# Twenty transposed steps an iteration: 8 copied out by VectorE and 12 by ScalarE, in place of every other step each

## The chip, the cores and the metric

One core of a Trainium2 chip runs the whole program. The metric is the device time of one launch in microseconds (us): the median of three runs before the change, and of the runs after it.

## The reference, cut to what matters

The input is 8 sequences of 512 tokens with 128 features. Each goes through a small gated network, an attention block with three branches, and the same network again. All is computed in float32.

```python
x = x + 0.5 * ffn(layernorm(x))
x = x + attn(layernorm(x))
x = x + 0.5 * ffn(layernorm(x))

def _attn(q, k, v, causal):          # 16 heads, 512 queries, 512 keys, head size 96, values of 32
    s = einsum('bhqd,bhkd->bhqk', q, k) / sqrt(96)
    if causal:
        s = where(tril, s, min)
    return einsum('bhqk,bhkd->bhqd', softmax(s), v)

a1 = _attn(q, k1, v1, causal=True)
a2 = _attn(q, ks, vs, causal=False)  # 32 chosen keys
a3 = _attn(q, kw, vw, causal=True)
out = g[:, 0] * a1 + g[:, 1] * a2 + g[:, 2] * a3
```

The two causal branches, a1 and a3, are what the change is about.

## The kernel before, in words

**Iterations and steps.** One iteration handles one sequence and one group of 4 heads: 8 x 4 = 32 iterations. In an iteration the two causal branches (a = 0 and a = 1) of the 4 heads are cut into 20 steps (`STEPS`, lines 33 to 44), ten of each branch. A step fills one PSUM bank with 512 columns of scores. A tile of 128 queries sees 128, 256, 384 or 512 keys, so steps are put together from tiles: step 5j holds two parts, of 128 and 384 columns; 5j+1 one part of 512; 5j+2 two parts of 256, of two heads; 5j+3 one part of 512; 5j+4 two parts of 128 and 384.

**What happens to a step.** TensorE computes the scores into one of three banks (`score_step`, L594, and the mask added by L599 or L602). VectorE takes the row maximum (`max_step`, L1297 and L1302). ScalarE takes the exponential into SBUF and sums it (`exp_step`, L818). VectorE inverts the sums (`invert_step`, L1325). GpSimd multiplies the probabilities by the inverse (`normalise_step`, L1007). TensorE transposes them, four blocks of 128 x 128, into one of two PSUM banks that take turns (`transpose_step`, L615; T_RING = 2). VectorE or ScalarE then copies the bank into the SBUF tensor `probs_t` (`move_step`: L1312 and L1316 on VectorE, L829 and L833 on ScalarE). A step of two parts of different width takes two copy instructions, any other one. When the ten steps of a branch have been copied, TensorE multiplies them with the values (`weighted_values`, L626).

**The order on each engine** is written out by hand: every engine goes through slots n = 0 to 19 of each iteration. In slot n, TensorE does the projections of that slot, the scores of step n and the transposes of step n-4. VectorE copies step n-5 if it is one of its own, then does what else stands in the slot (`extras`), the maximum of step n and the inverse of step n-1. ScalarE copies step n-5 if that is one of its own, takes other results out of PSUM, and then the exponential of step n. GpSimd normalises step n-1. The queues are in order: what waits holds up all behind it on the same engine.

**What waits for a copy.** The transposes of step n need the bank of step n-2 to be copied out (line 611), by whichever engine had that step. The products with the values need the copies of all ten steps of a branch (line 621): branch 0 at the start of slot 16, branch 1 at the start of slot 6 of the next iteration. Two semaphores count the copied steps, one for each engine.

**Besides the steps** the slots carry the work on whole sequences: while the four iterations of one sequence run (g = 0 to 3), the first network and the layer norms of the next sequence are made (`make`), and the last network of the sequence before is finished (`finish`). In slots 12 to 16 of g = 0, for one, VectorE takes the moments of the next sequence (L1077 to L1094), GpSimd the inverse root (L970), and VectorE normalises it (L1100). This repeats in seven of the eight sequences, since the last has no next.

Before the change the odd steps are VectorE's and the even ones ScalarE's:

```python
def vector_moves(n):
    return n % 2 == 1

def moved_by(n):
    return n // 2 + 1
```

Of the kernel before, what the change touches and what calls it, by code (L numbers as in the profile page):

```python
# [43 lines left out]
NS = len(STEPS)  # L44
# [17 lines left out]


def vector_moves(n):
    return n % 2 == 1


def moved_by(n):
    return n // 2 + 1


PAIR = 20 * 128
# [52 lines left out]
def macaron_kernel(nc, x, wr_t, wk_t, wv_t, mu_r, mu_k, w_lat, w_gate, w_imp, g_q, g_kv,  # L125
                   wc, wq, wl, wp, ident_c, mask_c, block_c, iota_c, cosk_c, sink_c,
                   coskr_c, sinkr_c, out):
    with ExitStack() as ctx:
# [3 lines left out]
        def sem(name):  # L132
            return ctx.enter_context(nc.semaphore(name))
# [14 lines left out]
        def keys_of(a, h, k):  # L148

            v = probs_t[:, h * PAIR:(h + 1) * PAIR].rearrange("p (k q) -> p k q", q=128)  # L150
            if a == 0:
                return v[:, 6 * k + 1:5 * k + NT + 1, :]
            return v[:, 6 * k:5 * (NT - 1) + k + 1:5, :]
# [106 lines left out]
        s_ev = {True: sem("s_ev_vector"), False: sem("s_ev_scalar")}  # L260
# [210 lines left out]
        def _(pe):  # L471
# [133 lines left out]
            def transpose_step(now, n):  # L605

                it = now.it
                pe.wait_ge(s_norm, it * NS + n + 1)
                m = n - T_RING
                if m >= 0 or not now.first:  # L610
                    pe.wait_ge(s_ev[vector_moves(m)], it * (NS // 2) + moved_by(m))
                o = t_bank[n % T_RING]
                p = n % P_RING * T
                for k in range(T // 128):
                    m = pe.transpose(o[:, k * 128:(k + 1) * 128], probs[:, p + k * 128:p + (k + 1) * 128], ident[:])  # L615
                m.then_inc(s_t, 1)

            def weighted_values(a, it):

                for d in (True, False):  # L620
                    pe.wait_ge(s_ev[d], it * (NS // 2) + (a + 1) * NS // 4)
                pe.wait_ge((s_v1, s_vw)[a], it + 1)
                v = (v1, vw)[a]
                for k in range(NT):
                    for h in range(HG):
                        m = pe.matmul(o_bank[32 * h:32 * h + 32, k * 128:T],  # L626
                                      v[:, k * 128 + 32 * h:k * 128 + 32 * h + 32], keys_of(a, h, k),
                                      start=False, stop=(a == 1 and k == NT - 1))
                if a == 1:
                    m.then_inc(s_o, 1)  # L630
# [36 lines left out]
            def extras(now, n):  # L667
# [16 lines left out]
                if n == PV_OLD:  # L684
                    if not now.first:
                        weighted_values(1, it - 1)
                    chosen_scores(now)
# [32 lines left out]
                if n == PV_NEW:  # L720
                    weighted_values(0, it)
# [14 lines left out]
            def slots(now, some, scores=True):  # L736
                for n in some:
                    extras(now, n)
                    if scores:
                        score_step(now, n)  # L740
                    if n >= T_LAG or not now.first:
                        transpose_step(now, n - T_LAG)
# [52 lines left out]
            for n in range(T_LAG):  # L795
                transpose_step(END, n - T_LAG)
            weighted_values(1, ITERS - 1)
            project(END, -1)
            for name, count in zip(FIN_UNITS, (20, 8, 0, 6)):
# [5 lines left out]
        def _(act):  # L805
# [116 lines left out]
            def slots(now, some):  # L922
                for n in some:
                    if (n >= EV_LAG or not now.first) and not vector_moves(n - EV_LAG):
                        move_step(now, n - EV_LAG)
                    extras(now, n)
                    exp_step(now, n)
# [33 lines left out]
            for n in range(EV_LAG):  # L961
                if not vector_moves(n - EV_LAG):
                    move_step(now, n - EV_LAG)
# [540 lines left out]
```

## Time and profile before

| | |
|---|---|
| median of 3 runs | 1608.69 us (1607.49 to 1608.79) |
| the profiled execution, its own time | 1609.63 us |
| its span, first to last instruction | 1607.8 us |
| mean granted TensorE clock | 0.995 |
| busy share of the span: TensorE, GpSimd, VectorE, ScalarE | 98%, 83%, 77%, 61% |

The span is the time from the first to the last instruction of the profiled execution; its own time is 1.8 us longer, and stands 0.94 us above the median of the runs. Engines in rows: PE is TensorE (PEld its weight loads), DVE VectorE, ACT ScalarE, POOL GpSimd. A matmul's duration in a row includes the pipeline, so that matmuls overlap; how fast TensorE goes is read from the starts. A wait is written in square brackets behind the row of the instruction that waited, with the releaser.

### The profile page before, as it was taken

Reading aid. Unit: us, or ns where it says so; the run is one execution under the profiler, and the core shown is the slowest. Engines: PE = TensorE matmul, PEld = TensorE weight load, DVE = VectorE, ACT = ScalarE, POOL = GpSimd, SP = SyncE. Lnnn points to the kernel's source line nnn. Section 1 sums busy time; section 2 is a strip of 40 time slices with the busy share of each in tenths; the row PEclk is TensorE's granted clock in tenths of the full one; section 3 lists DMA queues with packets and bytes.
Section 4 is the critical chain, followed back from the end, with each engine's and each line's share of the span. In section 5 each row is a group of like instructions: output and inputs, shape, how many; then the busy total and the mean of one; then the engine's idle time right before and its main releaser. Section 6 shows DMA issues by size and latency. Waiting matters only on the chain.

```text
span 1607.8 us, 31280 instructions
## 1 busy us (share of the span) xinstructions
PE 1579.1 (98%) x10164; PEld 1009.3 (63%) x10164; DVE 1246.1 (77%) x3407; ACT 973.3 (61%) x2936; POOL 1337.0 (83%) x1257
## 2 busy tenths in 40 slices
PE   8999999999999999999999999999999999999997
PEld 3566666666666666666666666666666665666663
DVE  5778877878778787878867888778877878777763
ACT  2466655756656666666666666666665756656663
POOL 1688888889888799888989889888888889889883
PEclk9999999999999999999999999999999999999998
DMA  3422232122322122221222222222232121322220
GB/s 94 109 60 56 53 90 53 49 59 54 86 60 51 52 76 67 56 60 43 76 73 53 58 60 74 58 59 53 53 93 51 52 60 50 89 73 58 64 55 7
DMA packets 78911, 100.31 MB, mean 62 GB/s; under 512 B 19360, under 2 KB 37024, under 8 KB 78752
## 3 DMA queue, kind: packets, MB, share of 16 engines
q1 hardware_dynamic: 77200, 97.36, 22.8%
q8 instruction: 84, 1.38, 0.4%
q10 hardware_dynamic: 1552, 0.95, 0.2%
q14 instruction: 75, 0.61, 0.1%
HBM read 27.99 MB, written 2.10 MB: 19 GB/s over the span
## 4 chain that ended last, share of the span: by engine, by line
PE 70%; DVE 14%; POOL 12%; issue 2%; ACT 1%; DMA 0%; POOLq 0%; DVEq 0%; ACTq 0%
PE bank L594 25%; PE bank L615 12%; PE bank L501 10%; POOL probs L1007 8%; PE bank L497 7%; PE bank L626 7%; DVE negmax L1302 2%; PE bank L599 2%; PE bank L637 2%; DVE probs_t L1316 1%; POOL heads L977 1%; DVE negmax L1297 1%; POOL heads L975 1%; DVE p L1287 1%; PE bank L719 1%
## 5 line engine op out<-in xcount | busy, mean ns | idle before, releaser
L1007 POOL TENSOR_SCALAR probs<-probs,linv 128x256 f32<-128x256 f32 (+3 forms) x1024 | 1121.7, 1108 | 207.8 <-DVE linv L1325 202.2
L818 ACT ACTIVATE probs<-bank,negmax 128x256 f32<-128x256 f32 (+3 forms) x1024 | 534.2, 526 | 500.6 <-DVE negmax L1302 393.3
L594 PE MATMUL bank<-heads 96*128 96x128 f32 (+3 forms) x2048 | 668.2, 438 | 0.2 <-issue 0.2
L1302 DVE TENSOR_REDUCE negmax<-bank 128x1 f32<-128x128 f32 (+2 forms) x768 | 367.1, 505 | 148.6 <-PE bank L602 94.7
L594 PEld LDWEIGHTS bank<-heads 96*128 96x128 f32 x2048 | 318.5, 190 | 165.7 <-issue 137.6
L615 PEld LDWEIGHTS bank<-ident,probs 128*128 128x128 f32 x2560 | 288.4, 141 | 173.6 <-issue 131.2
L615 PE MATMUL bank<-ident,probs 128*128 128x128 f32 x2560 | 386.1, 273 | 9.2 <-ACT probs_t L833 3.0
L818 ACT ACTIVATION_READ_ACCUMULATOR probs<-bank,negmax 128x1 f32 x1024 | 202.6, 198 | 0.0
L1316 DVE COPY probs_t<-bank 128x512 f32<-128x512 f32 (+2 forms) x384 | 179.5, 495 | 2.2 <-PE bank L615 2.2
L833 ACT ACTIVATE probs_t<-bank 128x128 f32<-128x128 f32 (+2 forms) x384 | 159.7, 454 | 1.8 <-PE bank L615 1.8
L1297 DVE TENSOR_REDUCE negmax<-bank 128x2 f32<-128x512 f32 x128 | 87.8, 686 | 57.1 <-PE bank L599 56.9
L599 PE MATMUL bank<-mask_b,ident_b 128*128 128x256 bf16 x384 | 105.5, 275 | 0.0
L1325 DVE RECIPROCAL linv<-lsum 128x2 f32<-128x2 f32 (+1 forms) x640 | 97.7, 153 | 1.8 <-ACT probs L818 1.4
L501 PE MATMUL bank<-xtb,wcw_s 128*128 128x512 f32 x192 | 98.9, 597 | 0.0
L501 PE MATMUL bank<-nqb,wq_s 96*128 96x512 f32 x186 | 95.8, 596 | 1.5 <-DVE p L1287 1.5
L975 POOL TENSOR_TENSOR heads<-heads 128x512 f32<-128x512 f32 x64 | 81.6, 1275 | 8.4 <-DVE heads L1266 8.4
L977 POOL TENSOR_TENSOR heads<-heads 128x512 f32<-128x512 f32 x64 | 87.5, 1366 | 0.0
L626 PE MATMUL bank<-probs_t,vw 128*32 128x512 f32 (+3 forms) x1024 | 77.7, 445 | 0.8 <-DVE probs_t L1316 0.8
L626 PE MATMUL bank<-probs_t,v 128*32 128x512 f32 (+3 forms) x1024 | 75.5, 436 | 0.0
L808 ACT ACTIVATE p2t<-bank 128x512 f32<-128x512 f32 x64 | 38.0, 593 | 46.0 <-PE bank L637 46.0
L602 PEld LDWEIGHTS bank<-mask_b,ident_b 128*128 128x128 bf16 x256 | 24.8, 97 | 61.4 <-issue 61.4
L599 PEld LDWEIGHTS bank<-mask_b,ident_b 128*128 128x128 bf16 x384 | 37.5, 98 | 37.2
(166 smaller groups left out, 1846.2 us busy)
## 6 DMA issues: line engine op xcount, KB each, us to landing
heads<-heads SPq DMA_DIRECT2D x768, 64.0 KB, 2.0
wcs_s<-in_wc SPq DMA_DIRECT2D x32, 256.0 KB, 2.7
wcw_s<-in_wc SPq DMA_DIRECT2D x32, 256.0 KB, 2.7
heads<-k_out SPq DMA_DIRECT2D x128, 64.0 KB, 2.0
wq_s<-in_wq SPq DMA_DIRECT2D x32, 144.0 KB, 2.5
heads<-m_ck SPq DMA_DIRECT2D x32, 128.0 KB, 2.0
x_all<-in_x SPq DMA_DIRECT2D x8, 256.0 KB, 4.2
wp_s<-in_wp SPq DMA_DIRECT2D x32, 64.0 KB, 2.0
```

The source lines that it names most:

```text
L497: m = pe.matmul(o[:, n * 128:(n + 1) * 128], src[:, n * 128:(n + 1) * 128], w, start=True, stop=True)
L501: ended(pe.matmul(begin(now, name, d)[:], w, src, start=True, stop=True), name)
L594: pe.matmul(o[:, at:at + w], qh[:, h * T + qt * 128:h * T + w], (k1h, kwh)[a][:, h * T:h * T + w], start=(at == 0), stop=False)
L599: m = pe.matmul(blocks[:, ends[0]:ends[1] + 1:ends[1] - ends[0], :], ident_b[:], mask_b[:, None, :].broadcast_to([128, 2, 128]), start=Fal ...
L615: m = pe.transpose(o[:, k * 128:(k + 1) * 128], probs[:, p + k * 128:p + (k + 1) * 128], ident[:])
L626: m = pe.matmul(o_bank[32 * h:32 * h + 32, k * 128:T], v[:, k * 128 + 32 * h:k * 128 + 32 * h + 32], keys_of(a, h, k), start=False, stop=( ...
L818: m = act.activation(probs[:, p + at:p + at + w], s_bank[S_BANK[n]][:, at:at + w], ACT.Exp, bias=negmax[:, r:r + 1], accum_out=lsum[:, i:i ...
L833: m = act.activation(place(a, h, 1, qt)[:, 0], src[:, at:at + w].rearrange("p (k q) -> p k q", q=128), ACT.Copy)
L1007: m = pool.tensor_scalar(cols, cols, linv[:, i + j:i + j + 1], None, ALU.mult)
L1297: m = dve.tensor_reduce(negmax[:, r:r + NT + 1:NT], src[:].rearrange("p (j k) -> p j k", j=2), axis=AX.X, op=ALU.max, negate=True)
L1302: m = dve.tensor_reduce(negmax[:, r:r + 1], src[:, at:at + w], axis=AX.X, op=ALU.max, negate=True)
L1316: m = dve.tensor_copy(place(a, h, 1, qt)[:, 0], src[:, at:at + w].rearrange("p (k q) -> p k q", q=128))
```

## The change

Which engine copies a step is decided by the place of the step in a group of five, not by odd and even. Steps 5j+1 and 5j+3 (one part of 512 columns) are VectorE's; steps 5j, 5j+2 and 5j+4 (two parts) are ScalarE's. That is 8 and 12 of 20 in an iteration, where each had 10. Steps 6, 8, 16 and 18 go from ScalarE to VectorE, and steps 5, 7, 9, 15, 17 and 19 from VectorE to ScalarE. The rest is the counting that the two semaphores need.

```diff
 def vector_moves(n):
-    return n % 2 == 1
+
+    return n % 5 in (1, 3)
+
+
+MOVES = {True: 2 * NS // 5, False: 3 * NS // 5}
 
 
 def moved_by(n):
-    return n // 2 + 1
+
+    same = [m for m in range(NS) if vector_moves(m) == vector_moves(n)]
+    return sum(m <= n % NS for m in same) + n // NS * len(same)
@@ transpose_step
                 m = n - T_RING
                 if m >= 0 or not now.first:
-                    pe.wait_ge(s_ev[vector_moves(m)], it * (NS // 2) + moved_by(m))
+                    pe.wait_ge(s_ev[vector_moves(m)], it * MOVES[vector_moves(m)] + moved_by(m))
@@ weighted_values
                 for d in (True, False):
-                    pe.wait_ge(s_ev[d], it * (NS // 2) + (a + 1) * NS // 4)
+                    pe.wait_ge(s_ev[d], it * MOVES[d] + (a + 1) * MOVES[d] // 2)
```

All lines behind the new ones stand six lines lower after the change (L1316 is L1322, L818 is L824, L833 is L839).

How the queues change, at three places of the first iteration and its successor. In the rows, `probs_t<-bank3` or `bank4` is a copy of a transposed step, `negmax` a maximum, `linv<-lsum` an inverse, `probs,lsum` an exponential, `heads<-bank..,cosk` and `sink` the products of the rotary embedding.

VectorE, slots 10 (its end) to 12, before: the copy of step 7 stands ahead of the moments (`m_xin`).

```order
L1302 TENSOR_REDUCE negmax<-bank1 128x1 x2
L1325 RECIPROCAL linv<-lsum 128x2
L1265 TENSOR_TENSOR heads<-bank6,sink 128x512
L1266 TENSOR_TENSOR heads<-bank6,cosk 128x512
L1302 TENSOR_REDUCE negmax<-bank0 128x1
L1325 RECIPROCAL linv<-lsum 128x2
L1312 COPY probs_t<-bank4 128x2x2x128
L1077 TENSOR_SCALAR m_xin<-x_all 128x512
L1080 BN_STATS m_stats<-m_xin 128x6 x4
L1297 TENSOR_REDUCE negmax<-bank2 128x2
L1325 RECIPROCAL linv<-lsum 128x1
```

The same stretch after, with the first row of slot 13: the copy of step 6 comes in front of the products of slot 11, that of step 7 is gone, and that of step 8 follows the inverse of step 11.

```order
L1308 TENSOR_REDUCE negmax<-bank1 128x1 x2
L1331 RECIPROCAL linv<-lsum 128x2
L1322 COPY probs_t<-bank3 128x4x128
L1271 TENSOR_TENSOR heads<-bank6,sink 128x512
L1272 TENSOR_TENSOR heads<-bank6,cosk 128x512
L1308 TENSOR_REDUCE negmax<-bank0 128x1
L1331 RECIPROCAL linv<-lsum 128x2
L1083 TENSOR_SCALAR m_xin<-x_all 128x512
L1086 BN_STATS m_stats<-m_xin 128x6 x4
L1303 TENSOR_REDUCE negmax<-bank2 128x2
L1331 RECIPROCAL linv<-lsum 128x1
L1322 COPY probs_t<-bank3 128x4x128
```

ScalarE, slots 9 (its end) to 13, before: it copies steps 6 and 8, behind the exponentials of steps 10 and 12.

```order
L818 ACTIVATE probs,lsum<-bank2,negmax 128x384
L808 ACTIVATE heads<-bank5 128x512
L818 ACTIVATE probs,lsum<-bank1,negmax 128x128
L818 ACTIVATE probs,lsum<-bank1,negmax 128x384
L833 ACTIVATE probs_t<-bank3 128x4x128
L818 ACTIVATE probs,lsum<-bank0,negmax 128x512
L808 ACTIVATE p2t<-bank5 128x512
L818 ACTIVATE probs,lsum<-bank2,negmax 128x256 x2
L833 ACTIVATE probs_t<-bank3 128x4x128
```

After: it copies steps 5 and 7, behind the exponentials of steps 9 and 11, and nothing in slots 11 and 13.

```order
L824 ACTIVATE probs,lsum<-bank2,negmax 128x384
L839 ACTIVATE probs_t<-bank4 128x128
L839 ACTIVATE probs_t<-bank4 128x3x128
L814 ACTIVATE heads<-bank5 128x512
L824 ACTIVATE probs,lsum<-bank1,negmax 128x128
L824 ACTIVATE probs,lsum<-bank1,negmax 128x384
L824 ACTIVATE probs,lsum<-bank0,negmax 128x512
L835 ACTIVATE probs_t<-bank4 128x2x2x128
L814 ACTIVATE p2t<-bank5 128x512
L824 ACTIVATE probs,lsum<-bank2,negmax 128x256 x2
```

VectorE, from the end of slot 19 to slot 2 of the next iteration, before: it copies steps 15 and 17.

```order
L1325 RECIPROCAL linv<-lsum 128x1
L1316 COPY probs_t<-bank4 128x128
L1316 COPY probs_t<-bank4 128x384
L1257 TENSOR_TENSOR heads<-bank5,cosk 128x512
L1258 TENSOR_TENSOR heads<-bank5,sink 128x512
L1302 TENSOR_REDUCE negmax<-bank0 128x1 x2
L1325 RECIPROCAL linv<-lsum 128x2
L1265 TENSOR_TENSOR heads<-bank6,sink 128x512
L1266 TENSOR_TENSOR heads<-bank6,cosk 128x512
L1302 TENSOR_REDUCE negmax<-bank1 128x1
L1325 RECIPROCAL linv<-lsum 128x2
L1312 COPY probs_t<-bank4 128x2x256
```

After: it copies step 16 alone, in slot 1, in front of that slot's products and of the maximum of step 1.

```order
L1331 RECIPROCAL linv<-lsum 128x1
L1263 TENSOR_TENSOR heads<-bank5,cosk 128x512
L1264 TENSOR_TENSOR heads<-bank5,sink 128x512
L1308 TENSOR_REDUCE negmax<-bank0 128x1 x2
L1331 RECIPROCAL linv<-lsum 128x2
L1322 COPY probs_t<-bank3 128x512
L1271 TENSOR_TENSOR heads<-bank6,sink 128x512
L1272 TENSOR_TENSOR heads<-bank6,cosk 128x512
L1308 TENSOR_REDUCE negmax<-bank1 128x1
L1331 RECIPROCAL linv<-lsum 128x2
```

## Rows read from the trace of the kernel before

**Rows 1.** Page, part 1: busy time of each engine, share, instructions.
```profile
PE 1579.1 (98%) x10164; PEld 1009.3 (63%) x10164; DVE 1246.1 (77%) x3407; ACT 973.3 (61%) x2936; POOL 1337.0 (83%) x1257
```

**Rows 2.** Waits of TensorE: who waited for whom, us in total, times, longest.
```profile
PE bank L615 <- ACT probs_t L833: 3.0, 10, 0.7
...
PE bank L615 <- ACT probs_t L829: 2.4, 7, 0.4
PE bank L615 <- POOL probs L1007: 2.3, 8, 1.1
```

**Rows 3.** Timeline of TensorE, 850 to 872 us: start, us, instruction, times, wait.
```profile
850.77 0.28 PE L599 MATMUL bank<-mask_b,ident_b 128*128 128x256 bf16 x1
851.30 0.63 PE L615 MATMUL bank<-ident,probs 128*128 128x128 f32 x4 [0.26 <-ACT probs_t L833]
...
861.15 0.22 PE L602 MATMUL bank<-mask_b,ident_b 128*128 128x128 bf16 x1
861.72 0.63 PE L615 MATMUL bank<-ident,probs 128*128 128x128 f32 x4 [0.35 <-ACT probs_t L829]
...
869.84 0.28 PE L599 MATMUL bank<-mask_b,ident_b 128*128 128x256 bf16 x1
870.11 0.63 PE L615 MATMUL bank<-ident,probs 128*128 128x128 f32 x4
...
871.61 0.60 PE L615 MATMUL bank<-ident,probs 128*128 128x128 f32 x4
```

**Rows 4.** Groups of instructions by form: busy us, mean ns, idle before.
```profile
L1316 DVE COPY probs_t<-bank 128x512 f32<-128x512 f32 x128 | 85.6, 669 | 0.0
...
L833 ACT ACTIVATE probs_t<-bank 128x512 f32<-128x512 f32 x128 | 76.1, 595 | 1.8 <-PE bank L615 1.8
```

**Rows 5.** The chain that ended last, 842 to 868 us: start, us, what.
```profile
842.28 0.65 DVE probs_t L1316 x2
...
847.22 1.99 POOL probs L1007 x2
...
849.78 1.56 POOL probs L1007
...
857.18 1.01 POOL m_rstd L970
...
865.50 0.11 PE bank L599
...
867.77 0.06 PE bank L602
```

**Rows 6.** Timeline of VectorE, three stretches.
```profile
843.85 0.69 DVE L1335 TENSOR_TENSOR p<-p,linv 128x512 f32<-128x512 f32 x1
...
847.05 0.67 DVE L1312 COPY probs_t<-bank 128x512 f32<-128x512 f32 x1
...
875.02 0.76 DVE L1302 TENSOR_REDUCE negmax<-bank 128x1 f32<-128x128 f32 x2 [0.51 <-PE bank L599]
```

**Rows 7.** Timeline of ScalarE, the exponential of step 1, 870 us.
```profile
870.31 0.69 ACT L818 ACTIVATE probs<-bank,negmax 128x512 f32<-128x512 f32 x1 [0.34 <-DVE negmax L1302]
```

**Rows 8.** Timeline of VectorE and of GpSimd, g = 2, 945 to 951 us.
```profile
945.31 0.69 DVE L1265 TENSOR_TENSOR heads<-bank,sink 128x512 f32<-128x512 f32 x1 [0.47 <-PE bank L501]
...
947.36 3.88 POOL L1007 TENSOR_SCALAR probs<-probs,linv 128x128 f32<-128x128 f32 x3 [0.60 <-DVE linv L1325]
```

**Rows 9.** Timeline of the last iteration, 1558 to 1564 us, four engines.
```profile
1558.07 3.37 POOL L1007 TENSOR_SCALAR probs<-probs,linv 128x256 f32<-128x256 f32 x3 [1.01 <-DVE linv L1325]
...
1560.01 0.60 ACT L818 ACTIVATE probs<-bank,negmax 128x384 f32<-128x384 f32 x1
...
1560.82 0.69 DVE L1335 TENSOR_TENSOR p<-p,linv 128x512 f32<-128x512 f32 x1
...
1560.79 0.60 PE L615 MATMUL bank<-ident,probs 128*128 128x128 f32 x4
...
1563.87 0.63 PE L615 MATMUL bank<-ident,probs 128*128 128x128 f32 x4 [0.67 <-ACT probs_t L833]
```

## The prediction, made before the change was run

> **What bounds the kernel now.** I read the page's busy times first, then the waits of TensorE, then its timeline around the longest of them, and last the chain of waits to see what stands behind a stop. TensorE is busy for 98% of the span, VectorE for 77%, ScalarE for 61%, GpSimd for 83% [rows 1]. So the copies that the change hands round are no bound by their sum: an engine that copies less saves nothing as such. They count only where TensorE stands still for one, or where a copy lies on a chain that ends in such a stop. The waits name three releasers ahead of the transposes: ScalarE's copies at L833, 10 times, at L829, 7 times, and GpSimd's normalisation, 8 times, 2.3 to 3.0 us each in total [rows 2]. The 7 is the number of sequences that have a next one to prepare, so the same place stops once in each of them. The timeline shows where, in the iteration g = 0 of one such sequence, and what a stop really costs, since a wait hidden behind the modelled end of a matmul is not in the sums. From the last score instruction to the first transpose TensorE needs 0.11 us behind the wide mask and 0.06 us behind the narrow one [rows 5]. At 851.30 it took 0.53 us, at 861.72 0.57, at 870.11 0.27 [rows 3]. So it stopped for 0.42, 0.51 and 0.16 us: 1.09 us in each of seven sequences, all for copies by ScalarE, of steps 8, 12 and 16.
>
> The chain says more: from 842 to 861 us it lies on VectorE, then GpSimd, and not on TensorE [rows 5]. TensorE would meet the second stop whenever it came, so the first one costs nothing by itself; taking it away alone makes the second longer.
>
> **What the change does, part by part.**
>
> *Costs of a copy.* One of 512 columns takes 669 ns on VectorE and 595 ns on ScalarE [rows 4]; a pair of 128 and 384 takes about 0.65 us on the chain [rows 5], and I take the same on ScalarE, being near its 0.6. No copy issues a DMA, and none stands in the queues of GpSimd or the DMA issuer; those feel the change only by the inverses that VectorE gives. On ScalarE, 39% idle, a longer copy is covered by its waits for maxima. That cover ends only where a copy is due at once: the places below.
>
> *Place A, g = 0, slots 10 to 16, and slots 0 and 1 behind them.* The copy of step 5, 0.65 us on the chain at 842.28 [rows 5], leaves VectorE, so the inverse of step 9 comes 0.65 earlier. The copy of step 6 comes into slot 11, 0.60 from start to start, so the inverse of step 10 is where it was, less 0.05. The copy of step 7, at 847.05 [rows 6], leaves slot 12, another 0.6, so the inverse of step 11 is some 0.6 earlier. GpSimd had step 10 done at 847.22 + 1.99 = 849.21 and began step 11 at 849.78: it stood for 0.57 us for that inverse [rows 5]. This goes, with the 0.05 above: GpSimd's run, which the chain follows without a gap to the inverse root at 857.18, comes 0.6 earlier. The copy of step 8, new in slot 13, follows that inverse and delays the variance and the inverse of step 12 by 0.6, in front of which 0.6 has been saved; GpSimd is still busy then. Behind the root come VectorE's normalisation, the maximum and exponential of step 16 and ScalarE's copy of step 12, unchanged in order: 861.72 becomes 861.12. TensorE, without its stops, would be there at 861.72 - 0.42 - 0.51 = 860.79, so 0.33 of 0.93 remain: 0.6 us gained. The first stop is gone since step 8 is copied behind the inverse of step 11, and no longer behind ScalarE's exponential of step 12.
>
> The third stop goes too: step 16 is copied in slot 1 by VectorE ahead of that slot's products, not by ScalarE behind the exponential of step 0. That is 0.16. In return step 17 moves to ScalarE, behind the exponential of step 1, which ends near 871.0 [rows 7]; with 0.59 of copy that is 871.6, just when TensorE wants the bank today, 871.61 [rows 3]. TensorE will come 0.76 earlier; the exponential, too, by 0.6 of the chain, 0.65 for the copy of step 15 and less 0.60 for that of step 16: 0.65. I put 0.05 to 0.1 on this new stop and take 0.05. Queued behind this copy are a projection's take and the exponential of step 2; no row of the waits has TensorE waiting for either [rows 2].
>
> A is then 0.6 + 0.16 - 0.05 = 0.7 us; seven times, 4.9 us. Ends: nothing, if the chain does not move and the third stop comes back at step 19, to 7 x 1.09 = 7.6 us, if all three stops go. I take 4.9, because the idle 0.57 stands in the rows.
>
> *Place B, g = 2, slots 10 to 14.* GpSimd runs without a break from 947.36 [rows 8] to the normalisation that TensorE waits for at the 8 stops in the waits [rows 2]. Here VectorE waits for TensorE in slot 11, 0.47 us [rows 8], so the time saved by step 5's copy is not banked, and the copy of step 6, 0.60, fills the wait and the 0.08 by which instructions overlap: 0.05 later, seven times, 0.35 us lost. Ends: nothing to 7 x 0.60 = 4.2.
>
> *Place C, the last iteration.* TensorE waits 0.67 us at 1563.87 for step 6's copy by ScalarE [rows 9]; VectorE has it earlier. But step 5's copy now follows ScalarE's exponential of step 9, which ends at 1560.6, so at 1561.25, where TensorE was at 1560.79 [rows 9]: 0.46 back. I take 0.2 gained, of 0 to 0.67.
>
> *All else.* The other steps that change engine have more room than the 0.7 us by which a copy behind an exponential is later. I cost them at nothing; their cover is the slot and more between a copy and the transposes two steps on.
>
> *Sum.* 4.9 - 0.35 + 0.2 = 4.75 us. The durations are those of the profiled execution, 1609.63 us (span 1607.8), 0.94 above the median of the runs; I take the difference off the median: 1608.69 - 4.75 = 1603.9.
>
> **The rivals.**
>
> *The gain ends at the next wait (no difference).* If GpSimd's run does not come earlier, the second stop swallows the first, and only the third is saved: 7 x 0.16 = 1.1, and with B and C 1.0 us: 1607.7. For it speaks that the chain lies on GpSimd for 11 us and that it is the second busiest engine; against it the idle 0.57. One way to it runs through the multiplication at L1335, which would come 0.65 earlier, while GpSimd is still at step 8. In the last iteration the same instruction runs at 1560.82 inside a run of GpSimd from 1558.07 to 1561.44 and takes 0.69 us [rows 9], as at 843.85 [rows 6]: it is not held up. The Trainium skill, page "SBUF — State Buffer", section "SBUF: two separate sides", has it that a VectorE instruction with two SBUF inputs and a GpSimd instruction that reads SBUF exclude each other, the later one blocked for the whole of the other. By that rule A's 0.6 would be lost again, and the time would be this rival's; this trace disagrees at that row, so I give the way little.
>
> *Slower, by the copy of step 16 in slot 1.* It pushes the maximum of step 1, so the exponential, so ScalarE's copy of step 17, by 0.6. If the 0.65 saved in slot 0 were lost to a wait, that copy would end at 872.2, 0.58 behind today's 871.61, in seven sequences: 4.1 us slower, and with B and C 1608.69 + 4.1 + 0.35 - 0.2 = 1612.9. It decides from the point where the exponential of step 1 ends later than today's 871.0. Against it: VectorE runs behind TensorE there, and its first wait after the normalisation is at 875.02 [rows 6].
>
> *The change does nothing.* The order of the queues shows it made as it says; no chance.
>
> **How the numbers follow.** A measurement of this kernel can tell some 0.2%, 3.2 us, from no change. The forecast, a gain of 3.2 to 8.3 us, gets 0.70; the gain that ends at the next wait 0.22; the slower one 0.08. The range reaches from all stops of A and C gone, 1608.69 - 7.6 - 0.7 = 1600.4, over the second case, up to 1608.5. It leaves out the slower case and a little on either side. Faster 0.70, same 0.22, slower 0.08.
>
> **What would show it.** In the profile after: VectorE's copies are 256 of 512 columns, 171 us; TensorE's waits for L833's line fall from 10 to 4 or fewer, those for L829's stay near 7, at about 0.2 each; GpSimd begins step 11 of g = 0 right behind step 10; the transposes at 870.11 follow the mask by 0.11. Wrong would be a GpSimd that still waits there, a stop before the transposes of step 19 above 0.3 us, or new stops in g = 1 or 3.

## The result, and the profile after

The kernel after takes 1622.56 us, median of 4 runs (1621.64 to 1624.18), beside 1608.74 us (4 runs, 1607.49 to 1610.57) of the kernel before in the same comparison: a ratio of 1.0088, with a 95% interval of 1.0073 to 1.0103. It is slower, by 13.8 us; the prediction was 1603.9. All times and rows here are of executions whose mean granted TensorE clock was 0.99 or more; one execution of kernel 9, at 0.555, took 2717.18 us and is left out.

The launch's start varies by a few microseconds from one execution to the next, so the kernels are compared below by the time from one sequence to the next as well. It is read from the starts of an instruction that runs once a sequence (the sum of the squared latents, L1178 before, L1184 after), as the median of its six intervals behind the first, which agree within 0.04 us in both traces. It is **193.13 us before and 194.68 after**: 1.55 us a sequence, or 10.9 of the 13.8 over the seven that have a next one. The rest lies in the first sequence, the last iterations and the start. A *stop* is, as in the prediction, the time by which a TensorE instruction began later than one usually begins behind the one ahead of it.

Busy times of the page after, to set beside [rows 1]:

```profile
PE 1582.2 (98%) x10164; PEld 1009.9 (62%) x10164; DVE 1211.7 (75%) x3215; ACT 1004.5 (62%) x3128; POOL 1332.3 (82%) x1257
```

VectorE has 34 us less, ScalarE 31 more; at 75% and 62% neither is a bound by its sum. The waits of TensorE after (releaser, us in total, times, longest), beside [rows 2]:

```profile
PE bank L600 <- ACT probs L824: 11.5, 14, 1.5
PE bank L503 <- ACT heads L814: 3.3, 8, 0.4
...
PE bank L621 <- ACT probs_t L839: 2.1, 4, 1.1
...
PE bank L507 <- ACT v L814: 1.4, 7, 0.2
...
PE bank L621 <- POOL probs L1013: 1.0, 2, 0.7
```

The old waits, of the transposes (L621 now), are nearly gone. Three of the rows are new, and none is for a copy: scores (L600) wait for an exponential, 14 times, twice in each of seven sequences; projections (L503 for `heads`, L507 for `v`) wait for ScalarE to take an earlier projection out of its bank, 8 and 7 times. Their stops in one sequence are 1.18 us in g = 0, 0.72 in g = 2, 0.58 and 0.36; with an old 0.35 and 0.19 that is 3.4 us, where the kernel before had 2.0. The difference, 1.4, is most of the 1.55; the rest comes right behind these stops, where TensorE's next instruction starts another 0.07 to 0.10 us later after three of the four.

**The largest stop**, g = 0, scores of step 15. Timeline of TensorE after, beside [rows 3]:

```profile
857.05 0.22 PE L608 MATMUL bank<-mask_b,ident_b 128*128 128x128 bf16 x1
...
861.00 1.14 PE L600 MATMUL bank<-heads 96*128 96x128 f32 x4 [1.01 <-ACT probs L824]
861.98 0.27 PE L605 MATMUL bank<-mask_b,ident_b 128*128 128x256 bf16 x1
862.09 0.60 PE L621 MATMUL bank<-ident,probs 128*128 128x128 f32 x4
```

The transposes follow the mask by 0.11 us, as they should. What is late is the score bank: step 15 takes the bank of step 13, whose exponential began only at 860.17. It waited for the maximum of step 13, on VectorE. ScalarE, then VectorE:

```profile
860.17 0.69 ACT L824 ACTIVATE probs<-bank,negmax 128x512 f32<-128x512 f32 x1 [2.08 <-DVE negmax L1308]
```

```profile
856.47 0.15 DVE L1331 RECIPROCAL linv<-lsum 128x1 f32<-128x1 f32 x1
856.54 0.67 DVE L1322 COPY probs_t<-bank 128x512 f32<-128x512 f32 x1
857.13 0.30 DVE L1092 TENSOR_TENSOR m_mv<-m_stats 128x4 f32<-128x4 f32 x1
...
858.34 1.19 DVE L1100 SCALAR_TENSOR_TENSOR m_var<-m_mv 128x4 f32<-128x4 f32 x1
859.46 0.68 DVE L1308 TENSOR_REDUCE negmax<-bank 128x1 f32<-128x512 f32 x1
```

An instruction of four columns takes 1.19 us. GpSimd at that time:

```profile
854.83 3.46 POOL L1013 TENSOR_SCALAR probs<-probs,linv 128x128 f32<-128x128 f32 x3 [0.63 <-DVE linv L1331]
858.26 1.26 POOL L981 TENSOR_TENSOR heads<-heads 128x512 f32<-128x512 f32 x1
```

Its subtraction of two SBUF operands began 0.08 us earlier and ends at 859.52; the small instruction ends at 859.53. The same place before, TensorE, VectorE, then GpSimd:

```profile
849.40 0.22 PE L602 MATMUL bank<-mask_b,ident_b 128*128 128x128 bf16 x1
...
849.52 0.16 DVE L1325 RECIPROCAL linv<-lsum 128x1 f32<-128x1 f32 x1
849.59 0.15 DVE L1086 TENSOR_TENSOR m_mv<-m_stats 128x4 f32<-128x4 f32 x1
...
850.66 0.16 DVE L1094 SCALAR_TENSOR_TENSOR m_var<-m_mv 128x4 f32<-128x4 f32 x1
850.74 0.68 DVE L1302 TENSOR_REDUCE negmax<-bank 128x1 f32<-128x512 f32 x1
...
851.31 1.28 POOL L975 TENSOR_TENSOR heads<-heads 128x512 f32<-128x512 f32 x1
```

There the variance ended 0.49 us ahead of the subtraction. Set against the mask of step 12 (849.40 before, 857.05 after), the inverse of step 11 is now 0.70 us earlier than before, and GpSimd's subtraction too: the gain that the prediction saw is there. The copy takes 0.59 of it, and the stretch from the first instruction of the variance to the maximum has grown from 1.15 to 2.33, of which the last instruction of the variance has 1.03. So the maximum is 1.07 late: -0.70 + 0.59 + 1.18.

**The same in g = 2**, the scores of step 15 at 962.37. VectorE, then GpSimd:

```profile
957.59 0.67 DVE L1322 COPY probs_t<-bank 128x512 f32<-128x512 f32 x1
958.18 1.07 DVE L1182 TENSOR_TENSOR m_xk<-m_lat 128x512 f32<-128x512 f32 x1
...
960.07 0.78 DVE L1187 TENSOR_SCALAR m_ms<-m_ms 128x4 f32<-128x4 f32 x1
...
960.83 0.68 DVE L1308 TENSOR_REDUCE negmax<-bank 128x1 f32<-128x512 f32 x1
```

```profile
956.22 3.37 POOL L1013 TENSOR_SCALAR probs<-probs,linv 128x128 f32<-128x128 f32 x3 [0.63 <-DVE linv L1331]
959.55 1.26 POOL L981 TENSOR_TENSOR heads<-heads 128x512 f32<-128x512 f32 x1
```

L1187 ends at 960.85, 0.04 us behind the subtraction. The groups of VectorE's instructions (busy us, mean ns) show that this is the rule, not one case: before, `m_var` had a mean of 208 ns and the two others 669 and 170.

```profile
L1100 DVE SCALAR_TENSOR_TENSOR m_var<-m_mv 128x4 f32<-128x4 f32 x25 | 12.3, 493 | 0.9
L1182 DVE TENSOR_TENSOR m_xk<-m_lat 128x512 f32<-128x512 f32 x8 | 8.2, 1025 | 0.0
L1187 DVE TENSOR_SCALAR m_ms<-m_ms 128x4 f32<-128x4 f32 x8 | 5.6, 704 | 0.3
```

**The two smaller stops.** ScalarE and TensorE in slot 2 of g = 2, and in slot 4 of g = 1:

```profile
928.43 0.59 ACT L835 ACTIVATE probs_t<-bank 128x512 f32<-128x512 f32 x1
928.91 0.60 ACT L814 ACTIVATE heads<-bank 128x512 f32<-128x512 f32 x1
...
929.65 1.13 PE L503 MATMUL bank<-wv_s,m_kr 128*128 128x128 f32 x8 [0.41 <-ACT heads L814]
```

```profile
882.12 0.65 ACT L839 ACTIVATE probs_t<-bank 128x128 f32<-128x128 f32 x2
882.64 0.70 ACT L814 ACTIVATE v<-bank,gb 128x512 f32<-128x512 f32 x1
...
883.49 1.10 PE L507 MATMUL bank<-m_xk,wk_s 128*128 128x512 f32 x2 [0.20 <-ACT v L814]
```

The copies of steps 17 and 19, new on ScalarE, stand ahead of the takes of `kw_n` and `v1` (`extras`), and an extra projection of the sequence's networks (`c_v`, `a_k`) wants the bank that these takes empty.

### The profile page after: what moved, and what is told of

It reads as the page before. It is cut to its first block, busy times and chain, and to the rows that moved or that the text cites. A ratio compares the mean times of both kernels' runs of the same rounds, so it can differ in the third digit from the quotient of the medians.

```text
span 1619.8 us, 31280 instructions
## 1 busy us (share of the span) xinstructions
PE 1582.2 (98%) x10164; PEld 1009.9 (62%) x10164; DVE 1211.7 (75%) x3215; ACT 1004.5 (62%) x3128; POOL 1332.3 (82%) x1257
## 4 chain that ended last, share of the span: by engine, by line
PE 73%; DVE 19%; POOL 3%; issue 3%; ACT 2%; DMA 0%; POOLq 0%; DVEq 0%; ACTq 0%
PE bank L600 27%; PE bank L621 12%; PE bank L507 9%; PE bank L632 8%; PE bank L503 7%; DVE negmax L1308 4%; DVE probs_t L1322 2%; PE bank L605 2%; POOL probs L1013 2%; PE bank L643 2%; DVE negmax L1303 2%; PE bank L497 1%; PE bank L725 1%; DVE heads L1263 1%; DVE m_stats L1086 1%
## 5 line engine op out<-in xcount | busy, mean ns | idle before, releaser
L824 ACT ACTIVATE probs<-bank,negmax 128x256 f32<-128x256 f32 (+3 forms) x1024 | 534.4, 529 | 476.2 <-DVE negmax L1308 417.0
L600 PE MATMUL bank<-heads 96*128 96x128 f32 (+3 forms) x2048 | 669.8, 439 | 14.4 <-ACT probs L824 11.5
L600 PEld LDWEIGHTS bank<-heads 96*128 96x128 f32 x2048 | 317.4, 190 | 184.3 <-issue 139.9
L621 PEld LDWEIGHTS bank<-ident,probs 128*128 128x128 f32 x2560 | 289.5, 141 | 162.3 <-issue 114.5
L621 PE MATMUL bank<-ident,probs 128*128 128x128 f32 x2560 | 385.8, 273 | 3.3 <-ACT probs_t L839 2.1
L824 ACT ACTIVATION_READ_ACCUMULATOR probs<-bank,negmax 128x1 f32 x1024 | 207.0, 202 | 0.0
L1322 DVE COPY probs_t<-bank 128x512 f32<-128x512 f32 x256 | 171.4, 669 | 2.0 <-PE bank L621 2.0
L839 ACT ACTIVATE probs_t<-bank 128x128 f32<-128x128 f32 (+1 forms) x512 | 167.7, 387 | 2.6 <-PE bank L621 2.6
L507 PE MATMUL bank<-xtb,wcw_s 128*128 128x512 f32 x192 | 98.3, 594 | 0.0
L507 PE MATMUL bank<-nqb,wq_s 96*128 96x512 f32 x186 | 95.9, 596 | 1.5 <-DVE p L1293 1.5
L835 ACT ACTIVATE probs_t<-bank 128x512 f32<-128x512 f32 x128 | 75.2, 587 | 0.8 <-PE bank L621 0.8
L608 PEld LDWEIGHTS bank<-mask_b,ident_b 128*128 128x128 bf16 x256 | 24.8, 97 | 61.5 <-issue 61.5
```

Of the source, the lines that this page charges most:

```text
L507: ended(pe.matmul(begin(now, name, d)[:], w, src, start=True, stop=True), name)
L600: pe.matmul(o[:, at:at + w], qh[:, h * T + qt * 128:h * T + w], (k1h, kwh)[a][:, h * T:h * T + w], start=(at == 0), stop=False)
L824: m = act.activation(probs[:, p + at:p + at + w], s_bank[S_BANK[n]][:, at:at + w], ACT.Exp, bias=negmax[:, r:r + 1], accum_out=lsum[:, i:i ...
L839: m = act.activation(place(a, h, 1, qt)[:, 0], src[:, at:at + w].rearrange("p (k q) -> p k q", q=128), ACT.Copy)
L1322: m = dve.tensor_copy(place(a, h, 1, qt)[:, 0], src[:, at:at + w].rearrange("p (k q) -> p k q", q=128))
```

## The experiments

Theories. **H**: VectorE is held while GpSimd's instruction of two SBUF operands runs, and the moved copy of step 8 pushed the variance into it; with it the takes behind copies on ScalarE. **Q**: nothing is held; the copy's 0.6 us in front of the maximum of step 13 is the loss. **S**: the prediction's slower case, the copy of step 16 in slot 1. The column "us a sequence" is read from each run's profile as above (the six intervals lie within 0.1 us, but in 6, where two are 194.24, and in 11, 192.64 to 193.06; for 9 it is from its second run); the ratio is against the kernel before in the same comparison, with its 95% interval.

| kernel | us a sequence | median us | ratio |
|---|---|---|---|
| before | 193.13 | 1608.7 | |
| after | 194.68 | 1622.56 | 1.0088 [1.0073, 1.0103] |
| 1 copy of step 8 behind | 192.93 | 1609.71 | 1.0007 [0.9998, 1.0017] |
| 2 subtraction ahead | 194.10 | 1618.07 | 1.0062 [1.0047, 1.0077] |
| 3 takes first | 194.27 | 1618.50 | 1.0070 [1.0055, 1.0085] |
| 4 both 1 and 3 | 192.50 | 1606.54 | 0.9996 [0.9987, 1.0005] |
| 5 steps 5 to 9 alone | 193.65 | 1613.95 | 1.0021 [1.0012, 1.0031] |
| 6 steps 15 to 19 alone | 194.00 | 1617.11 | 1.0039 [1.0024, 1.0054] |
| 7 number 5 with 1 | 191.90 | 1600.87 | 0.9942 [0.9927, 0.9957] |
| 8 step 8 back to ScalarE | 193.06 | 1610.58 | 1.0002 [0.9992, 1.0011] |
| 9 one operand for GpSimd | 193.46 | 1616.79 | 1.0050 [1.0034, 1.0067] |
| 10 number 1, two takes | 192.01 | 1602.27 | 0.9963 [0.9950, 0.9976] |
| 11 before, subtraction ahead | 192.88 | 1606.5 (one run) | |

**1. The copy of step 8 behind the slot's other work.** VectorE's `slots`, slot 13 only:

```diff
-                    if (n >= EV_LAG or not now.first) and vector_moves(n - EV_LAG):
+                    moves = (n >= EV_LAG or not now.first) and vector_moves(n - EV_LAG)
+                    late = n in (13,)
+                    if moves and not late:
                         move_step(now, n - EV_LAG)
                     extras(now, n)
+                    if moves and late:
+                        move_step(now, n - EV_LAG)
```

> Against the kernel after (1622.6 us), one thing moves: in slot 13 VectorE first does that slot's other work (in g = 0 the variance of the next sequence, in g = 2 the squares of the latents) and then copies step 8; the maximum of step 13 follows as before. The work ahead of that maximum is the same, only its order changes. Theory H (VectorE is held by GpSimd's addition of two SBUF operands, L981, 858.26 to 859.52 in g = 0 and 959.55 to 960.81 in g = 2): the variance ends at about 857.9, ahead of the addition, its last instruction takes 0.16 us and not 1.19, the stop of TensorE ahead of the scores of step 15 falls from 1.18 to 0.15 or less in g = 0, from 0.72 to 0.2 or less in g = 2; a new stop of up to 0.1 us ahead of the transposes of step 10, whose bank is free later. Seven sequences at 1.0 + 0.6 us and 1.5 us in the first: about 1610. Theory Q (the copy's 0.6 us stand ahead of the maximum, whatever GpSimd does): the maximum of step 13 comes when it does now, both stops stay, 1622.6.

193.13 before, 194.68 after, 192.93 here: the order alone is worth 1.75 us a sequence, with the same instructions ahead of the maximum. Q falls. VectorE and GpSimd in g = 0:

```profile
852.11 0.15 DVE L1092 TENSOR_TENSOR m_mv<-m_stats 128x4 f32<-128x4 f32 x1
...
853.18 0.16 DVE L1100 SCALAR_TENSOR_TENSOR m_var<-m_mv 128x4 f32<-128x4 f32 x1
853.26 0.68 DVE L1322 COPY probs_t<-bank 128x512 f32<-128x512 f32 x1
853.86 0.68 DVE L1308 TENSOR_REDUCE negmax<-bank 128x1 f32<-128x512 f32 x1
```

```profile
853.82 1.27 POOL L981 TENSOR_TENSOR heads<-heads 128x512 f32<-128x512 f32 x1
```

The variance ends 0.48 us ahead of the subtraction, and the copy and the maximum, which read PSUM, run beside it at 0.68 us each, 0.67 and 0.68 elsewhere. Both stops ahead of step 15 are gone.

**2. GpSimd's subtraction ahead of the normalisation of step 11.**

```diff
+                    if n == 12 and not now.last:
+                        rotate_queries(0, now.it + 1)
                     if n or not now.first:
                         normalise_step(now, n - 1)
...
-                    if n in (12, 13) and not now.last:
+                    if n == 13 and not now.last:
                         rotate_queries(n - 12, now.it + 1)
```

> Against the kernel after, VectorE's queue is untouched; GpSimd alone changes: in slot 12 it does its rotary subtraction (L981, 1.26 us) ahead of the normalisation of step 11 and not behind it. H: in g = 0 the subtraction is over at about 855.5, the last instruction of the variance (858.34 in the kernel after) then runs beside the normalisation and takes 0.16 to 0.4 us and not 1.19; the stop ahead of step 15 in g = 0 falls from 1.18 to 0.4 or less; in g = 2 L1187 takes 0.17 to 0.5 and not 0.78, but L1182 may stay at 1.07, so 0.72 falls to 0.1 to 0.5. The normalisations of steps 11 and 12 come 0.6 us later, with 1 us of room. About 1622.6 - 1.5 - 7 x 1.1 = 1613, between 1611 and 1616. Q: VectorE's order is the same, both stops stay, 1622.6 or more.

The stop in g = 0 fell to 0.66, not to 0.4, and that in g = 2 stayed at 0.70: the time, 1618, is above the range expected. The subtraction met another instruction of the variance, its first (GpSimd, then VectorE):

```profile
853.58 1.27 POOL L981 TENSOR_TENSOR heads<-heads 128x512 f32<-128x512 f32 x1
```

```profile
853.99 0.88 DVE L1094 TENSOR_TENSOR m_mv<-m_stats 128x4 f32<-128x4 f32 x1
```

0.88 us where it takes 0.15 alone, to 854.87, the subtraction's end being 854.85. L1100's line, here L1102, took 0.17. So the number missed, and the miss is one more case of H: the hold went with the subtraction, not with the instruction.

**3. ScalarE's takes ahead of its copies in slots 2 and 4.** The same edit as in 1 in ScalarE's `slots`, for `n in (2, 4)`.

> Against the kernel after, ScalarE alone changes: in slots 2 and 4 it first takes the projections (kw_n and v1) out of PSUM and then copies steps 17 and 19. If the projections of g = 2 (c_v, 929.65) and of g = 1 (a_k, 883.49) wait for takes that stand behind the copies, the stops of 0.58 and 0.36 us go, and the ones ahead of step 15 (1.18 and 0.72) stay: 1622.6 - 7 x 0.94 = 1616.0. If TensorE would be late there for another reason, the stops stay and the time with them, 1622.6.

The stops of 0.58 and 0.36 are gone, those ahead of step 15 are 1.19 and 0.73 as before. But the time fell by 0.41 a sequence, not 0.94: a new stop of 0.55 came in g = 1. ScalarE and TensorE there:

```profile
879.93 0.58 ACT L814 ACTIVATE heads<-bank 128x512 f32<-128x512 f32 x1
880.41 0.59 ACT L835 ACTIVATE probs_t<-bank 128x512 f32<-128x512 f32 x1
...
881.15 0.63 PE L621 MATMUL bank<-ident,probs 128*128 128x128 f32 x4 [0.39 <-ACT probs_t L835]
```

In that iteration no projection wants the bank, but the transposes of step 19 want that of step 17, now copied half a microsecond later.

**4. Both edits.**

> The edits of the first and the third run together. H with the takes: all four new stops go, what the change saves (the transposes stops of 0.42, 0.51, 0.16 and 0.33 us a sequence) stays saved: 1622.6 - 12.4 - 6.6 = 1603.6, between 1600 and 1607, faster than the kernel before. Q: at best the takes alone, 1616.

All four stops are gone, but the new one, of 0.73 here, stays. 0.63 us a sequence faster than before would be 4.4 us over seven; the medians show 1.6, and the interval 2.1 at the most, short of the 1603.6 expected: no gain clear of noise. In this profile the time up to the second sequence's mark is 1.7 us longer than in that of before. The trace shows where: between 50 and 54 us and between 54 and 58 us TensorE's mean granted clock is 0.77 and 0.80, so part of each stretch at the lower level of 1.2 GHz, where the profile of before has 1.00 in both, and its instructions there fall back by 1.7 us. What lowered it is not shown.

**5 and 6. The change for one branch alone.**

```diff
-    return n % 5 in (1, 3)
+    return n % 5 in (1, 3) if n % NS < 10 else n % 2 == 1
```

Number 6 has `>= 10` in the place of `< 10`. The counting for the semaphores is adapted, here and in 8.

> The change for steps 5 to 9 alone; steps 15 to 19 are copied as before. The time from one sequence to the next is 193.13 us before and 194.68 us after the change. Theory H (VectorE held by GpSimd's addition in slot 13; takes of ScalarE behind copies in slots 2 and 4): the stops of 1.18 and 0.72 us ahead of step 15 are in it, those of 0.58 and 0.36 us ahead of the projections are not, and the old 0.16 us ahead of the transposes of step 18 is back: 193.13 + 1.18 + 0.72 - 0.42 - 0.51 - 0.33 = 193.8 us a sequence, about 1613. Rival S (the prediction's slower case, the copy of step 16 in slot 1, carries the loss): no loss in it, 193.13 or below, 1608 or below.

> The change for steps 15 to 19 alone; steps 5 to 9 are copied as before. H with the takes: the stops of 0.58 and 0.36 us ahead of the projections of g = 2 and g = 1 are in it, the stops ahead of step 15 are not, of the old ones 0.16 goes: 193.13 + 0.58 + 0.36 - 0.16 = 193.9 us a sequence, about 1614. S: all of the loss is here, 194.6 us a sequence, with a stop ahead of the transposes of step 19 in slot 3 of about 0.6.

193.65 and 194.00, for 193.8 and 193.9: the two losses add up (0.52 + 0.87 = 1.39 of 1.55). S falls: 5, without step 16, has a loss of its own. In 6 the largest stop is 0.59, ahead of a projection; the one ahead of the transposes of step 19, S's, is 0.25. Neither sum came out term by term. In 5 the old 0.16 ahead of step 18, expected back, stays away. In 6 that 0.25 was not in the sum, and the old 0.33 in g = 2 is gone there too, with smaller stops in its place, so that the number agrees partly by luck.

**7. Number 5 with edit 1.**

> The change for steps 5 to 9 alone, and in slot 13 VectorE copies step 8 behind that slot's other work. By H nothing of the loss is left and the gain of the prediction's place A and B is kept: the stops of 0.42, 0.51 and 0.33 us go, 0.16, 0.35 and 0.24 stay: 193.13 - 1.26 = 191.9 us a sequence, 1608.2 - 8.8 = 1599.5, faster than both kernels. By Q (the copy's 0.6 us count ahead of the maximum, wherever they stand) 193.8 and 1613.

191.90, as worked out, and 1600.87 us: 0.6% faster than before. The order in slot 13 is worth 1.75 us a sequence again (193.65 to 191.90). Its stops are 0.14, 0.17 and 0.35, all at old places; the first is what is left of the old 0.51.

**8. Step 8 alone given back to ScalarE.**

```diff
-    return n % 5 in (1, 3)
+    return n % 5 in (1, 3) and n % NS != 8
```

> The kernel after with step 8 alone given back to ScalarE (7 and 13 of 20). H and Q both: the stops of 1.18 and 0.72 us ahead of step 15 go, since the variance and the squares come 0.6 us earlier and the maximum of step 13 too. They differ from each other by nothing here; the run prices the one step. The 0.58 and 0.36 stay, and the copy of step 8 behind ScalarE's exponential of step 12 brings back a stop ahead of the transposes of step 10, up to the old 0.42, in one or more of the four iterations: 194.68 - 1.9 + 0.4 = 193.2 us a sequence, 1612. If ScalarE's copy of step 7 in slot 12 now also delays the one of step 8, up to 0.5 more in each iteration, 195 us and 1625.

193.06: with step 8 off VectorE's slot 13 the stops of 1.18 and 0.72 go. A stop ahead of the transposes in g = 0 comes back, as expected, but not the one of step 10, 0.42 before, which stays away: it is that of step 14, with 0.27 of its old 0.51. Moving the copy within its engine (1) is worth a little more than moving it off.

**9. One operand in the place of two.** This leaves the subtraction out, for all three rotations. The rows below are of a second run, one execution of 1615.04 us beside 1608.98 of the kernel before:

```diff
-    pool.tensor_tensor(dst[:, w:2 * w], src[:, 0:w], src[:, w:2 * w], ALU.subtract).then_inc(done, 1)
+    pool.tensor_scalar(dst[:, w:2 * w], src[:, 0:w], 1.0, None, ALU.mult).then_inc(done, 1)
```

> The kernel after, with GpSimd's rotary subtraction in its slot (L981) replaced by a multiplication of its first operand by 1.0: one operand from SBUF in place of two, same place, same size. It leaves out the subtraction, for all three rotations. H as the rows so far have it (a GpSimd instruction of two operands holds a two-operand instruction of VectorE to its end; one of one operand and 512 columns holds it only where it begins in the first half microsecond, as 0.39 us of L1182): the last instruction of the variance in g = 0 (1.19 us in the kernel after, begun 0.09 us behind L981) takes 0.4 to 0.7 us, and the stop ahead of step 15 falls from 1.18 to 0.4 to 0.8; L1187 in g = 2 (0.78) takes 0.2 to 0.6. Rival R (any instruction of GpSimd that reads SBUF holds it to its end): 1.19 or more, since such a multiplication takes 1.56 us and not 1.26; the stop grows to 1.4. Q (nothing is held): no change, 1.18.

> The kernel of the run with GpSimd's subtraction replaced by a multiplication of one operand, once more, since that run's profile fell on an execution at the lower clock and its rows can't be set beside the others. The subtraction is left out here too. As before: H (one operand holds only what begins in its first half microsecond) the last instruction of the variance takes 0.4 to 0.7 us in g = 0, stop 0.4 to 0.8; R (any reading instruction holds to its end) 1.19 us or more, stop 1.2 to 1.4; Q 1.18. The median of the first run, 1616.8, lies 5.8 us below the kernel after, so H is favoured and R and Q are not.

GpSimd and VectorE of the second run, same place, begun 0.08 us apart as in the kernel after:

```profile
854.60 1.48 POOL L981 TENSOR_SCALAR heads<-heads 128x512 f32<-128x512 f32 x1
```

```profile
854.68 0.54 DVE L1100 SCALAR_TENSOR_TENSOR m_var<-m_mv 128x4 f32<-128x4 f32 x1
```

0.54 us in the place of 1.19, though GpSimd's instruction is longer, 1.48 in the place of 1.26; the stop is 0.52 for 1.18, and L1187 in g = 2 takes its 0.17 again. R (any reading instruction holds to its end) falls, Q once more.

**10. The whole change with edit 1, and the take first only where a projection waits**, `(now.g, n) in ((2, 2), (1, 4))`.

> The whole change (8 and 12), with step 8 copied behind the other work of slot 13, and the take ahead of the copy in two places only: kw_n ahead of step 17 in g = 2, v1 ahead of step 19 in g = 1. Against the run with the takes ahead everywhere (192.49 us a sequence) the stop of 0.73 us ahead of the transposes of step 19 in g = 1 shrinks to the 0.24 us of the run without (there the copy of step 17 is late behind the exponential of step 1, and with it the copy of step 16): 192.0 us a sequence, 1608.2 - 1.1 x 7 = 1600.5. If that stop is due to something else and stays at 0.7, 192.5 and 1604.

192.01, and the stop ahead of the transposes of step 19 is 0.25, as worked out. The change as it was made, 8 and 12 copies, is faster than the kernel before once three instructions stand elsewhere.

**11. The hold without any copy moved**: edit 2 in the kernel before.

> The kernel before, no copy moved: GpSimd alone does the rotary subtraction of slot 12 ahead of the normalisation of step 11, so that in g = 0 it runs from about 849.2 to 850.5, beside the variance that VectorE begins at 849.59. H: one of the first instructions of the variance (0.15 us now) is held to 850.5, the maximum of step 13 comes 0.4 to 0.8 us later, and a stop of 0.2 to 0.5 us ahead of the scores of step 15 appears in g = 0 where there is none. Q: no instruction of VectorE is longer than now, no such stop.

GpSimd and VectorE in g = 0:

```profile
847.65 1.27 POOL L975 TENSOR_TENSOR heads<-heads 128x512 f32<-128x512 f32 x1
```

```profile
848.06 0.88 DVE L1088 TENSOR_TENSOR m_mv<-m_stats 128x4 f32<-128x4 f32 x1
```

The first instruction of the variance is held to the subtraction's end, and a stop of 0.32 us stands ahead of step 15 where there was none. The kernel still gains some 0.2 a sequence, since the old second and third stops (0.51, 0.16) are gone.

## Why the prediction was wrong, step by step

**Place A: the mechanism held, and a stretch of it was costed at nothing.** The copies of steps 5 and 7 left VectorE, GpSimd's run came 0.70 us earlier (0.6 predicted), and the three old stops are gone. In run 10, where the new holds are gone, A leaves 0.13 and 0.25 of them, the second being the new stop at step 19: 1.09 - 0.38 = 0.71 us gained, for the 0.7 predicted. What failed is the sentence on step 8: it "delays the variance and the inverse of step 12 by 0.6, in front of which 0.6 has been saved; GpSimd is still busy then". The saving was there, but the delayed variance does not cost what it cost before: it fell upon GpSimd's subtraction, and the stretch up to the maximum grew by 1.18 us. That GpSimd was busy was taken for cover; it was the cause. And the maximum of step 13, behind the variance, has little room: the scores of step 15 want its bank. The prediction did not look for that wait, since no row of before had it.

**The rule that was put aside.** The Trainium skill, page "SBUF — State Buffer", section "SBUF: two separate sides", spoke against the change, and the prediction gave it little on one row, L1335 at 1560.82, unharmed inside GpSimd's run [rows 9]. That row was a poor witness. The last of the three multiplications in that run is 1.56 us long, so it began at 1558.07 + 3.37 - 1.56 = 1559.88, and L1335 came 0.94 us into it; at 843.85 [rows 6] it came 1.47 us into such a multiplication. In the trace after the same instruction, now L1341, once came early (VectorE, GpSimd):

```profile
71.67 1.15 DVE L1341 TENSOR_TENSOR p<-p,linv 128x512 f32<-128x512 f32 x1
```

```profile
68.25 4.90 POOL L1013 TENSOR_SCALAR probs<-probs,linv 128x512 f32<-128x512 f32 x4
```

Here the last of four began at 68.25 + 4.90 - 1.56 = 71.59, 0.08 us ahead, and the instruction takes 1.15 for 0.69. So the row of before showed only that the later part of a multiplication by one column of scalars lets such an instruction pass; it said nothing of its beginning, nor of an addition or subtraction of two tensors. For these the trace of before had a row, which the prediction did not use:

```profile
L1155 DVE SCALAR_TENSOR_TENSOR x_all<-m_sig,x_all 128x512 f32<-128x512 f32 x8 | 13.4, 1678 | 0.3
```

It has two SBUF inputs. The first of the eight, with no instruction of GpSimd beside it, takes 0.69 us; the other seven, each begun within 0.01 us of GpSimd's addition L977 (1.27 us), take 1.81 or 1.82 and end 0.55 behind it.

That page of the Trainium skill has the later one blocked for the whole of the other: the runs agree for the subtraction of two operands (1.19 us, 0.88, 0.88, each to its end), and disagree for one operand, which held 0.54 - 0.16 = 0.38 us of 1.48 (run 9). The rival worked out from the rule, 1607.7, was wrong too: it put the hold on the multiplication at L1335 and on GpSimd's chain, and it came upon the variance and the maximum behind it.

**Place B** counted the copy of step 6 alone, a loss of 0.05 us. The old stop of 0.33 us in g = 2 went (in run 6 too, where step 6 is copied as before, so not by that copy's move alone), and the copy of step 8 in slot 13 brought 0.72 by the same hold. Run 10, without it, has no stop in that stretch.

**Place C**: the three stops in the middle of the last iteration were 0.34, 0.34 and 0.83 us and are 0.34, 0.59 and 0.26: 0.32 gained, of 0.2 predicted.

**"All else" at nothing** failed on ScalarE. The cover named, the room between a copy and the transposes two steps on, is right for the copies, but what stands behind a copy has another. For step 17 the prediction named the take queued behind it and found that "no row of the waits has TensorE waiting for either"; without the copy ahead there was no reason for such a row. It cost 0.58 and 0.36 us a sequence.

**The slower rival** had the right sign and the wrong place. The stop at step 19 is real, 0.24 or 0.25 us in the runs where the rest is mended (0.05 predicted in A, 0.58 in the rival), but in the kernel after itself, where TensorE comes later, it is 0.06 of the loss of 1.55. What decided was not among the rivals at this price.

**The signs.** Of the signs that the prediction named, L833's waits fell from 10 to 4 (L839 now), GpSimd began step 11 right behind step 10, and the transposes of step 18 follow the mask by 0.11. L829's waits, to stay near 7, are gone (L835 now), and one sign of being wrong came: a new stop in g = 1, 0.36 us.

## What to carry to other kernels

When an instruction is put in front of others in a queue, price all that it pushes, by what runs on the neighbour engine at the new time, and follow to the end who waits for each of them; a wait that the trace of before doesn't show is no sign of room. A rule against a change is not refuted by one row: look at where in the other instruction that row began, and of which kind the other was, and go through the trace of before for rows that are longer than the shortest of their kind: here L1155 showed the hold before anything was changed. Before a copy is given to another engine, try its place within the slot: here the order of two pieces of work on one engine was worth 1.75 us a sequence, more than the choice of the engine.

## What the runs showed of the hardware

- A VectorE instruction of two SBUF inputs begun just behind GpSimd's operation of two tensors (128x512, 1.26 us) ends with it, within 0.02 us: 1.19 us for 0.16 (128x4). Begun just behind GpSimd's multiplication of one tensor (1.48 us) it took 0.54. Begun 0.94 us into one, nothing.
- An operation of VectorE with one SBUF input and two constants (128x4, 0.17 us) was held as well, 0.78 us, to the subtraction's end. The Trainium skill, page "SBUF — State Buffer", section "Who interferes with whom", has it that such operations, too, can take the pair of ports shared with GpSimd. The trace of before has such a row beside a multiplication of one tensor: L1183 at 950.69 takes 0.58 us, 0.16 where nothing runs beside it, and ends 0.03 behind GpSimd's run of multiplications (947.36 + 3.88). The maximum and the copy from PSUM beside the same subtraction were not longer (run 1).
- What decides is who begins first: in the kernel before the squares of the latents (L1176) took 0.67 us every time; where they began 0.17 us ahead of GpSimd's multiplication, that took 1.94 us in place of 1.56. In the kernel after, where they begin 0.15 us behind it, they take 1.07 and it takes 1.56.
